# Linear attention in 64 by 64 products, the residual brought to a bank by one-hot products, tile A ahead of tile B

**Profiler page.** The page is one execution under the profiler, slowest core; times in us unless marked ns, Lnnn a source line. Parts: engine busy times, 40 slices in busy tenths (PEclk is TensorE's granted clock), DMA queues, the critical chain, the costliest instruction groups (busy, mean ns, idle before and its releaser), DMA issues.

```text
span 169.0 us, 3797 instructions; the slowest of 8 cores (167.8 to 169.0 us)
## 1 busy us (share of the span) xinstructions
PE 159.9 (95%) x1336; PEld 130.2 (77%) x1336; DVE 123.6 (73%) x465; ACT 91.3 (54%) x244; POOL 58.2 (34%) x103
## 2 busy tenths in 40 slices
PE   7988999899899999999999999999999898999994
PEld 7757888588677865575677899978988796776993
DVE  5776684677967978974757996779568799835782
ACT  4346462355247651076556758459056764877581
POOL 6311598069901895012001000311316715301340
PEclk9999999999999999999999999999999999999999
DMA  4899995000000000000000000000000000000001
GB/s 59 190 309 294 218 342 234 8 2 0 0 4 2 0 4 0 0 0 0 4 0 0 6 0 0 19 0 17 4 0 0 0 6 0 0 4 0 0 4 31
DMA packets 3394, 7.43 MB, mean 44 GB/s; under 512 B 416, under 2 KB 2224, under 8 KB 3248
## 3 DMA queue, kind: packets, MB, share of 16 engines
q1 hardware_dynamic: 3056, 7.06, 14.8%
q10 hardware_dynamic: 320, 0.14, 0.5%
HBM read 6.93 MB, written 0.13 MB: 42 GB/s over the span
## 4 chain that ended last, share of the span: by engine, by line
PE 66%; DVE 14%; ACT 5%; DMA 4%; POOL 4%; issue 3%; SPq 1%; POOLq 1%; DVEq 0%; ACTq 0%
PE act_bank L410 34%; PE dve_bank L410 23%; PE act_bank L414 6%; DMA pack_consts<-in_consts 4%; PE dve_bank L414 3%; DVE CV L1892 2%; POOL lg L1449 2%; POOL rstd L1375 1%; DVE stats L1567 1%; DVE XN L1588 1%; DVE X L1662 1%; DVE mv L1572 1%; SPq L1008 1%; ACT QS L1047 1%; POOL pack_l L1428 1%
## 5 line engine op out<-in xcount | busy, mean ns | idle before, releaser
L410 PE MATMUL act_bank<-ones_row 128*128 128x128 f32 x308 | 42.9, 290 | 1.0 <-POOL ones_row L1457 1.0
L410 PEld LDWEIGHTS act_bank<-ones_row 128*128 128x128 f32 x308 | 39.7, 203 | 1.4 <-POOL ones_row L1457 1.0
L1375 POOL TENSOR_TENSOR rstd<-mv,mhalf 128x1 f32<-128x1 f32 (+2 forms) x21 | 13.2, 630 | 78.7 <-DVE mv L1572 78.7
L410 PE MATMUL act_bank<-XT,pack_l 128*128 128x144 f32 (+4 forms) x92 | 19.1, 330 | 0.8 <-ACT XT L1047 0.8
L1132 ACT ACTIVATE probs_or_hidden<-act_bank 128x512 f32<-128x512 f32 (+4 forms) x36 | 15.0, 473 | 5.9 <-PE act_bank L410 5.7
L1071 ACT ACTIVATE probs_or_hidden<-act_bank 128x144 f32<-128x144 f32 (+1 forms) x32 | 10.3, 336 | 13.5 <-PE act_bank L410 13.1
L1796 DVE TENSOR_REDUCE QN<-dve_bank 128x3 f32<-128x462 f32 (+1 forms) x30 | 15.6, 573 | 1.3 <-PE dve_bank L410 1.1
L410 PEld LDWEIGHTS act_bank<-XT,pack_l 128*128 128x128 f32 (+1 forms) x92 | 13.2, 187 | 3.0 <-ACT XT L1047 1.3
L1662 DVE SCALAR_TENSOR_TENSOR X<-dve_bank,GATE,X 128x128 f32<-128x128 f32 x40 | 13.2, 346 | 3.0 <-PE dve_bank L410 2.0
L410 PE MATMUL dve_bank<-pack_l,probs_or_hidden 128*128 128x128 f32 (+1 forms) x128 | 14.6, 278 | 0.0
L410 PE MATMUL act_bank<-QS,KBM 128*128 128x128 f32 (+2 forms) x64 | 13.2, 313 | 0.4 <-ACT QS L1047 0.2
(11 more groups left out here) (306 smaller groups left out, 344.2 us busy)
## 6 DMA issues: line engine op xcount, KB each, us to landing
pack_l<-in_l SPq DMA_DIRECT2D x2, 768.0 KB, 10.8
pack_l2f<-in_l2f SPq DMA_DIRECT2D x1, 1024.0 KB, 19.3
pack_l<-in_l SPq DMA_DIRECT2D x1, 648.0 KB, 17.5
pack_l<-in_l SPq DMA_DIRECT2D x1, 640.0 KB, 20.2
pack_l<-in_l SPq DMA_DIRECT2D x1, 532.5 KB, 7.8
pack_l1f<-in_l1f SPq DMA_DIRECT2D x1, 512.0 KB, 12.9
rows<-in_rows SPq DMA_DIRECT2D x1, 460.0 KB, 13.9
pack_l<-in_l SPq DMA_DIRECT2D x1, 264.0 KB, 14.5
```

The source lines that it names most:

```text
L410: return pe.matmul(o, lhs, rhs, start=start, stop=stop, **k)
L1375: pool.tensor_tensor(rstd[:, n, 0:k], mv[:, n, 0:k, 1], mhalf[:, 0:k], ALU.pow).then_inc(norm_rstd, 1)
```

**Starting point.**

- time, median of 3 runs: 171.46 us (170.14 to 172.23)
- the profiled execution: 170.74 us, span 169.0 us on its slowest core (167.8 to 169.0)
- granted TensorE clock: 0.999 to 1.0 of full speed on every core
- busy share of the span: PE 95%, PEld 77%, DVE 73%, ACT 54%, POOL 34%
- the chain that ended last: PE 66%, DVE 14%, ACT 5%, DMA 4%, POOL 4%, issue 3%
- filler products (ones by ones): 308 instructions, 42.9 us

**Reference program.**

```python
# layer 2, attention; B=4, S=512, D=128, 16 heads of 8
att = einsum('bhnd,bhde,bhn->bhne', q_prime, kv, z)
att = att.reshape(bsz, -1, D_MODEL)      # (b,h,n,e) -> rows of 16 tokens of ONE head
out = att @ dense_w + dense_b
return _layernorm(out, ln_gamma, ln_beta)
# layer 2, experts
logits = xf @ Wg + bg
idx = argmax(softmax(logits))
h = gelu(einsum('th,ehi->tei', xf, W1) + b1)
y = einsum('tei,eih->teh', h, W2) + b2
out = y[token, idx]
# around them
x = x + _L2_xattn_ref(_layernorm(x), ctx, ctx, mask)
x = x + _L2_ffn_ref(_layernorm(x), ...)
```

**Patch.** A LATE tile's rows are reordered so that runs 0 to 3 of all heads come first. A spread then needs four columns per head in place of eight, and each of the eight products becomes two of 64 by 64, in opposite corners of the array. The residual rows come by products with one-hot columns (`PLACES`) into a bank of VectorE's, in place of the DMAs; GpSimd adds the shift to the QUERY and FAR tiles ahead. VectorE carries tile A up to its second norm's statistics before it takes B's bank, writes A's normalised rows before B's sum, and writes B's inside A's gates. TensorE transposes B after A's second expert. Some filler is taken out.

```diff
@@ constants, buffers
+        rin4=p // RL % RH == np.arange(RH)[None],          # RH = 4
+        PLACES = sb("PLACES", [P, 2, 2, RB, RH])
@@ spread(i, half)
-            shape = [P, n, H, RB]
+            shape = [P, n, H, RH]
@@ TensorE, linear_attention
+            def late_rows(b):
+                pe.wait_ge(places_ready, 1)
+                pe.wait_ge(x_added[QUERY[0]], 1)
+                pe.wait_ge(x_final, 1)
+                for i in range(2):
+                    for c in range(J):
+                        k = (NEAR, FAR)[c % 2]
+                        places = PLACES[:, i, c // 2].rearrange("p h r -> p (h r)")
+                        o = b[W * c:W * c + W, i * D:(i + 1) * D]
+                        last = mm(o, places, X[k][:, 0, :], tile_position=(0, W * c))
+                last.then_inc(dve_filled, 1)
...
-                keep_warm(5)
                 wait_loaded(pe, "rows")
-                for i, s in enumerate(LATE):
+                late = ("late_rows",)
+                banks = [open_v(*h) for h in (("out2", LATE[0]), late, ("out2", LATE[1]))]
+                outs = banks[::2]
+                for b in outs:
+                    mm(b[:, 0:D], ones_row[0:1, :], w["bd2"][0:1], stop=False)
+                for i, b in enumerate(outs):
                     if i == 1:
-                        keep_warm(3)
-                    b = open_v("out2", s)
-                    mm(b[:, 0:D], ones_row[0:1, :], w["bd2"][0:1], stop=False)
+                        late_rows(banks[1])
                     pe.wait_ge(spread_ready[i], 1)
                     for e in range(E8):
                         if e == E8 // 2:
                             pe.wait_ge(spread_half_ready[i], 1)
-                        last = mm(b[:, 0:D], SPREAD[i][:, e, :], w["wd2"][:, e * D:(e + 1) * D], start=False, stop=e == E8 - 1)
+                        for r in (0, P // 2):
+                            half = slice(r, r + P // 2)
+                            last = mm(b[half, 0:D], SPREAD[i][half, e, :], w["wd2"][half, e * D:(e + 1) * D], start=False, stop=e == E8 - 1, tile_position=(r, r))
                     last.then_inc(dve_filled, 1)
@@ TensorE, l2_ffn (ScalarE's copies follow the same order)
-                keep_warm(15)
-                for s in LATE:
-                    norm_t(5, s)
+                keep_warm(8)
+                norm_t(5, LATE[0])
...
-                wait_a("XT", 5, LATE[1])
...
+                        if (i, e) == (0, 1):
+                            norm_t(5, LATE[1])
                         if (i, e) == (0, 2):
+                            wait_a("XT", 5, LATE[1])
                             l2_logits(LATE[1])
@@ SyncE
-            for k, s in ((0, NEAR), (1, FAR)):
-                sp.wait_ge(x_final[s], 1)
-                for i in range(2):
-                    sp.dma_start(XL[k * P // 2:(k + 1) * P // 2, i, :], X[s][i:P:2, 0, :]).then_inc(x_moved, 16)
@@ GpSimd
+            for i in range(2):
+                last = pool.tensor_copy(PLACES[:, i], ident.rearrange("p (h g r x) -> p g h r x", h=RB, g=2, x=2)[..., i])
+            last.then_inc(places_ready, 1)
             power(3)
-            power(4)
-            add_shift()
+            add_bias(FAR, w["lnb"], 3)
+            power(2)
+            add_bias(QUERY[0], w["lnb"], 4)
+            power(2)
@@ VectorE, linear_attention
-                ns = []
-                for i, s in enumerate(LATE):
-                    b = bank("out2", s)
-                    n = norm_start(lambda _, k: b[:, 0:D], 1e-6, rows(s))
-                    free(centre(n, lambda _, k: b[:, 0:D], lambda _, k: O2[:, i, :], w["lng"], rows(s)))
-                    ns.append(n)
-                freed()
-                ms = []
-                dve.wait_ge(x_shifted, 1)
-                for i, s in enumerate(LATE):
-                    wait_rstd(ns[i])
-                    link(stt(X[s][:, 0, :], O2[:, i, :], rstd[:, ns[i], 0:1], X[s][:, 0, :], ALU.mult, ALU.add))
-                    ms.append(ln_start(s))
-                for n, s in zip(ms, LATE):
-                    ln_end(n, s)
+                A, B = LATE
+                n, last = out_centred(0, A)
+                free(last)
+                freed()
+                late = bank("late_rows")
+                m = late_normed(0, A, n)        # sum with the bank's rows, statistics of the next norm
+                n, last = out_centred(1, B)
+                note(last)
+                ln_end(m, A)
+                sync()
+                m = late_normed(1, B, n)
+                dve.sem_inc(dve_free, 1)
+                dve.sem_inc(dve_free, 1)
+                return m
@@ VectorE, l2_gates(A, lambda: ln_end(m, B))
                 first_best(L, M, 0, 1)
+                beside()
                 cp(GATE[s], L[:, 1]).then_inc(oh_ready, 1)
```

More of the change, by code:

```diff
@@ L51 @@
 RB, RL = 8, 16
+RH = RB // 2
 HR = 2 * RB
@@ L65 @@
 FIRST_SINGLE = 9
-NORM_EPS = ((0, 7, 1e-5), (7, 8, 1e-6), (8, 11, 1e-5), (11, 15, 1e-6), (15, NORMS, 1e-5))
+NORM_EPS = ((0, 7, 1e-5), (7, 8, 1e-6), (8, 11, 1e-5), (11, 14, 1e-6), (14, 15, 1e-5), (15, 16, 1e-6), (16, NORMS, 1e-5))
 BIG = 2.0 ** 100
@@ L88 @@
     ident=[("ident", P)],
-    consts=[("blk", P), ("ind8", RB), ("tok16", HR), ("tok32", HR), ("rsel", P), ("ind16", H), ("jind", H), ("jrem", H), ("ind4", J), ("desc", NE)],
+    consts=[("blk", P), ("ind8", RB), ("tok16", HR), ("tok32", HR), ("rsel", P), ("ind16", H), ("jind", H), ("jrem", H), ("ind4", J), ("rin4", RH), ("desc", NE)],
     ctx=[("CT", C), ("CT4", J * W)],
@@ L249, in build @@
         ATT2 = sb("ATT2", [P, 2, D])
-        SPREAD = [v.rearrange("p (e c) -> p e c", e=E8) for v in (QN[FAR][:].rearrange("p t h w -> p (t h w)"), CV[NEAR][:].rearrange("p k c -> p (k c)"))]
+        SPREAD = [v[:, 0:E8 * H * RH].rearrange("p (e c) -> p e c", e=E8) for v in (QN[FAR][:].rearrange("p t h w -> p (t h w)"), CV[NEAR][:].rearrange("p k c -> p (k c)"))]
         O2 = Q2
         OHT = sb("OHT", [NE, 2 * P])
+        PLACES = sb("PLACES", [P, 2, 2, RB, RH])
         freed_packs = [packs[f"l0_{i}"][:, k * FF:(k + 1) * FF].rearrange("p (k n) -> p k n", k=NH) for i, m in ((0, 2), (1, 3), (2, 3)) for k in range(m)]
@@ L310, in build @@
         qhh_ready = [sem(f"qhh_ready{s}") for s in range(len(COLS))]
-        x_final = [sem(f"x_final{s}") for s in range(2)]
-        x_moved, x_shifted = sem("x_moved"), sem("x_shifted")
+        x_final = sem("x_final")
         spread_ready = [sem(f"spread_ready{i}") for i in range(2)]
@@ L322, in build @@
         oh_ready = sem("oh_ready")
+        places_ready = sem("places_ready")
         th_ready, th_sines = sem("th_ready"), sem("th_sines")
@@ L354, in spread @@
             n = E8 // 2
-            shape = [P, n, H, RB]
+            shape = [P, n, H, RH]
             e = slice(half * n, (half + 1) * n)
-            return (SPREAD[i].rearrange("p e (h r) -> p e h r", h=H)[:, e],
+            return (SPREAD[i].rearrange("p e (h r) -> p e h r", r=RH)[:, e],
                     ATT2[:, i, :].rearrange("p (e h o) -> p e h o", e=E8, o=1)[:, e].broadcast_to(shape),
-                    w["ind8"].rearrange("p (x o r) -> p x o r", x=1, o=1).broadcast_to(shape))
+                    w["rin4"].rearrange("p (x o r) -> p x o r", x=1, o=1).broadcast_to(shape))
         def hidden_of(n, n_cols):
@@ L1410, in high_halves @@
                 last.then_inc(qhh_ready[s], 1)
-            def add_shift():
-                pool.wait_ge(x_moved, 4 * 16)
-                pool.tensor_tensor(XL[:], XL[:], w["lnb"].rearrange("p (o d) -> p o d", o=1).broadcast_to([P, 2, D]), ALU.add).then_inc(x_shifted, 1)
             def query_roots():
@@ L1970, in linear_attention @@
                     l1_added(NEAR, i)
-                    if i == 0:
-                        dve.sem_inc(x_final[NEAR], 1)
                     ns.append(ln_start(s))
@@ L1998, in linear_attention, with out_centred, late_normed, l2_gates @@
                     if i == 0:
+                        dve.wait_ge(x_added[FAR], 2)
                         l1_added(FAR, 0)
-                        dve.sem_inc(x_final[FAR], 1)
+                        dve.sem_inc(x_final, 1)
                 ns = []
-                for i, s in enumerate(LATE):
+                def out_centred(i, s):
                     b = bank("out2", s)
                     n = norm_start(lambda _, k: b[:, 0:D], 1e-6, rows(s))
-                    free(centre(n, lambda _, k: b[:, 0:D], lambda _, k: O2[:, i, :], w["lng"], rows(s)))
-                    ns.append(n)
-                freed()
-                ms = []
-                dve.wait_ge(x_shifted, 1)
-                for i, s in enumerate(LATE):
-                    wait_rstd(ns[i])
-                    link(stt(X[s][:, 0, :], O2[:, i, :], rstd[:, ns[i], 0:1], X[s][:, 0, :], ALU.mult, ALU.add))
-                    ms.append(ln_start(s))
-                for n, s in zip(ms, LATE):
-                    ln_end(n, s)
-            def l2_gates(s):
```

(23 more changed lines are left out.)

**Forecast.** One chain through VectorE's spreads, TensorE's dense products and normalisation was to bound the kernel. A's logits at 122.2 instead of 124.34 us, less 0.35 and about 0.7 us, were said to leave 1.6 to 1.9 us: 169.7 us, range 167.8 to 171.8.

**Outcome.** New time over old: 1.0092, so slower.

The kernel became slower: 171.99 us median (170.95 to 172.84, 20 runs) against 170.20 us (169.98 to 173.99, 20 runs) for the kernel before in the same session. The ratio is 1.0092, 95% interval 1.0074 to 1.0109, so 0.7 to 1.1% slower. The profiled execution took 171.46 us, with a span of 169.7 us on its slowest core.

A forecast was written before the change was run, and what follows sets the result against it.

The forecast's parts named there:

- faster by 1.6 to 1.9 us: Whole kernel: gain left after the costs of B's normalisation and transpose, expected to reach the kernel's end through TensorE's experts.
- all three banks be opened first: Ahead of tile A's product: opening needs FAR's last sum, about 114.75 us; biases then run to 115.25.
- The three sizes: TensorE after the biases: product A to 117.35 us, late rows to 117.85, product B to 119.95.
- The 64 by 64 products: Dense products on TensorE: expected to overlap in pairs, twice the instructions in the same 2.1 us.
- The way to a slower kernel that the prediction named: Quadrants don't overlap: each product 4.2 us, B ends 4 us later, kernel about 174 us; slower by over 2%: 0.09.
- The order with tile A ahead: After product B: A's normalised rows at 120.9 us instead of 122.69, logits read near 122.2 instead of 124.34.
- B's normalisation inside A's gates: VectorE after A's normalised rows: costs 0.35 us of the gain back.
- TensorE's wait for B's transpose: TensorE after the second expert: waits about 0.7 us.

**Why the prediction was wrong.**

The forecast was 169.7 us (range 167.8 to 171.8), faster by 1.6 to 1.9 us. Measured were 171.99 us against 170.20 us, 0.9% slower. The 169.7 us was counted from the 171.46 us of three runs of the kernel before; from 170.20 us the same gain would give 168.3 to 168.6 us, so the forecast is off by more than its distance to 171.99 us shows.

**The main cause: an idle stretch of TensorE's that halves its clock.** The change took out five filler products ahead of tile A's product and opened three banks at once, the last of which VectorE frees only after FAR's sum. TensorE then sits idle for 1.35 us. On seven of eight profiled cores its granted clock falls from 2.4 to 1.2 GHz for about 3.4 us behind that, and from the biases to the end of tile B's product it takes 6.6 to 6.7 us instead of the 5.0 us of the core whose clock stayed. With only the five filler products put back, every core kept a clock of 1.0 and the kernel took 169.66 us (ratio 0.9969 to the kernel before); with an idle stretch of 1.84 us put into the kernel before, whose products are all 128 by 128, the clock fell too and it took 175.02 us (1.0244). With the banks opened one by one and no filler put back, the stretch went, and it took 168.71 us (0.9910). So the fall needs the idle stretch, and the smaller products alone don't bring it. Whether they add to it, so that the same 1.35 us ahead of full-size products would do less, was not tried.

**The step that failed.** The prediction let all three banks be opened first, at 114.75 us, and so had the idle stretch in its sum, but gave it only the price of the later start. It then sized tile A's product, the products that bring the residual rows and tile B's product at 2.1, 0.5 and 2.1 us for every core, which put the clock's loss at nothing without a reason. The three sizes hold where the clock holds: 1.96, 0.65 and 1.96 us. On the other cores it was up to 3.6 us for tile A's product alone, and 1.6 us more for the three. The kernel's time is that of its slowest core: over the 20 runs, 26 of 160 core spans had a clock of 1.0 (median 167.3 us), 115 had 0.99 (169.1 us) and 19 had 0.98 (170.4 us). No run had eight undisturbed cores, and eleven had at least one at 0.98.

**The 64 by 64 products.** The prediction had two of them overlap, in the same time as one full-size product, and that was right: 32 instructions took 1.96 us where 16 full-size ones take 2.05 us. The way to a slower kernel that the prediction named, quadrants that don't overlap, did not happen; it came by the clock. The Trainium skill, TensorEngine Tiling (Array Packing), section Key Properties, says that different tiles can execute weight loads and matmuls in parallel, and the trace agrees by that number.

**The order with tile A ahead.** VectorE was to carry tile A through its norms before it takes B's bank, so that A's logits are read about 2.1 us sooner. The mechanism was right, its size too large. On the core with the full clock they are read 1.56 us sooner (10.01 us after the denominators instead of 11.57). A's normalised rows start 8.0 us after the denominators, as forecast (8.1); from there to the logits the prediction allowed 1.3 us, where it took 1.65 in the kernel before and 2.0 now. Filler is most of that: eight products of it hold A's transpose on that core until 121.11 us, though its rows are ready at 120.52. Cut to four, with the filler ahead of tile A's product back, the logits come at 9.54 us and the kernel takes 169.16 us (0.9933).

**What it costs behind.** The prediction priced B's normalisation inside A's gates at 0.35 us and TensorE's wait for B's transpose at 0.7 us. Taken off 2.1 us they leave 1.1 us, so its own 1.6 to 1.9 us does not come out of its terms. The trace of the core with the full clock has B's logits 2.80 us behind A's instead of 2.17, and from there to layer 3 nothing changes, so 0.94 us is left of the 1.56. The two prices together were too high (0.63 us in place of 1.05), and the result still lay under the forecast, because the sum took off less than it named.

**The front part.** GpSimd now adds the norm's shift to one tile while VectorE normalises another, at two places: two normalisations at about 90 us took 0.88 us instead of 0.60, and one at about 107 us took 0.47 us instead of 0.35, in every kernel that has the addition. From the first of them to the denominators it is about 22.97 us instead of 22.65, on every core, so 0.3 us is lost that the prediction had at nothing. That leaves about 0.6 us of gain for an undisturbed core; with the filler back the time fell by 0.5 us. That the two engines share something is inferred from their overlap, and wasn't tried alone.

**What to carry to other kernels.**

Before taking out filler that keeps TensorE busy, or before holding TensorE back behind a wait for several banks, find the idle stretch that is left, and price the products behind it at half clock as well. Look at the granted clock of every core, since the time is the slowest core's and a fall that a few cores escape still sets it. Opening a ring's banks only where each is first written can shorten such a wait and was worth more here than putting filler back (0.9910 against 0.9969). Work moved to an idle engine may still cost: here VectorE's normalisations took longer in every kernel in which GpSimd adds beside them.

**What the runs showed of the hardware.**

- An idle stretch of 1.35 us was followed by about 3.4 us at 1.2 GHz in seven of eight cores, and in the eighth, with the same idle stretch, by none. Idle stretches of 0.25 us at the same place were followed by none, and so was one of 0.73 us at about 44 us of the kernel before, whose clock stayed at 1.00 throughout. The Trainium skill, TensorE: Matmul & The Clock Gate, section Part 1: The HAM clock gate, says that activity releases a throttle which is the default, and that the monitor's window runs free of the kernel. By that rule the same stretch can meet cores differently, and the trace agrees: core 7 of the kernel after escaped, as did core 6 of the kernel before with an idle stretch of 1.84 us.
- The clock can fall when TensorE has been busy again for over a microsecond (core 4 of the kernel after: busy from 114.93 us, 1.00 in 114 to 116 us, 0.65 in 116 to 117), and it can fall inside the idle stretch (core 4 of the kernel before with an idle stretch: 0.84 in 113 to 114 us, idle until 113.90). So the products that look slow need not be the ones to blame.
- The clock can stay low for longer: core 4 of the kernel before with an idle stretch was at half speed from before 114 to after 123 us, about 10 us, and took 172.9 us where the core that escaped took 169.5 us. Why it lasted longer there stays open.
- At half clock (core 4 of the kernel after) the sixteen 32-column instructions took 1.08 us instead of 0.65, less than twice as long.
